# Quantised attention: the spread keys of a sequence lie contiguous in SBUF

### Which function is being tuned?

```python
def _fq(x, delta, zp, n_bits):
    xi = _round_ste(x / delta) + zp
    xq = jnp.clip(xi, 0.0, 2.0 ** n_bits - 1.0)
    return (xq - zp) * delta

def _attn(x, ctx, wq, wk, wv, wo, bo, dq, dk, dv, dw):
    b, n, _ = x.shape
    m = ctx.shape[1]
    q = (x @ wq).reshape(b, n, H, DH).transpose(0, 2, 1, 3)
    k = (ctx @ wk).reshape(b, m, H, DH).transpose(0, 2, 1, 3)
    v = (ctx @ wv).reshape(b, m, H, DH).transpose(0, 2, 1, 3)
    sim = jnp.einsum('bhid,bhjd->bhij', _fq(q, dq, 128.0, 8), _fq(k, dk, 128.0, 8)) * SCALE
    attn = jax.nn.softmax(sim, axis=-1)
    out = jnp.einsum('bhij,bhjd->bhid', _fq(attn, dw, 0.0, 8), _fq(v, dv, 128.0, 8))
    out = out.transpose(0, 2, 1, 3).reshape(b, n, D)
    return out @ wo + bo

h1 = _ln(x, ln1_g, ln1_b)
x = _attn(h1, h1, a1_wq, a1_wk, a1_wv, a1_wo, a1_bo, d_q1, d_k1, d_v1, d_w1) + x
h2 = _ln(x, ln2_g, ln2_b)
x = _attn(h2, context, a2_wq, a2_wk, a2_wv, a2_wo, a2_bo, d_q2, d_k2, d_v2, d_w2) + x
```

### What does the change do?

The tile of spread keys is laid out by slot, sequence, head and key instead of by slot, head, and then sequence and key (self) or key and sequence (77 keys). A sequence's keys of all four heads, and any chunk of them, are then contiguous for both stages. The rounding of the 77-key stage writes its keys in sequence order rather than interleaved. Each spreading DMA writes four runs per partition (one per sequence) where it wrote one.

```diff
-        kbd = sb("kbd", [128, SLOTS, HPG, 4 * M], BF16)
+        kbd = sb("kbd", [128, SLOTS, 4, HPG * M], BF16)
...
         def k_rows(b, j):
-            rows = kbd[KR * j:KR * j + KR, b // 4 % SLOTS, :, :]
-            if own:
-                return rows.rearrange("p i (s m) -> p i s m", s=4)[:, :, b % 4, :]
-            return rows.rearrange("p i (m s) -> p i m s", s=4)[:, :, :, b % 4]
+            return kbd[KR * j:KR * j + KR, b // 4 % SLOTS, b % 4, :]
 
         def k_chunk(b, j, ch):
-            rows = kbd[KR * j:KR * j + KR, b // 4 % SLOTS, :, :]
-            if own:
-                return rows[:, ch, (b % 4) * M:(b % 4 + 1) * M]
-            at = 4 * chunks[ch] + b % 4
-            return rows.rearrange("p i x -> p (i x)")[:, at:at + 4 * (RT - 1) + 1:4]
+            return k_rows(b, j)[:, chunks[ch]:chunks[ch] + RT]
...
-                last = nc.tensor.matmul(S[:, g, 0:COLS].rearrange("p (i m) -> p i m", i=HPG), q_of(b, j),
+                last = nc.tensor.matmul(S[:, g, 0:COLS], q_of(b, j),
                                         k_rows(b, j), start=True, stop=True)
...
                 for i in range(HPG):
-                    sp.dma_start(kbd[i:125 + i:4, s, i, :], kT[i:125 + i:4, g % 2, :]).then_inc(*s_kbd[s].up(16))
+                    sp.dma_start(kbd[i:125 + i:4, s, :, i * M:(i + 1) * M],
+                                 kT[i:125 + i:4, g % 2, :].rearrange("p (r m) -> p r m", r=4)).then_inc(*s_kbd[s].up(16))
...
-                    if own:
-                        out, src = to[:, 0:4 * M], P[:, 0:4 * M]
-                    else:
-                        out = to[:, 0:4 * M].rearrange("p (m s) -> p s m", s=4)
-                        src = P[:, 0:4 * M].rearrange("p (s m) -> p s m", s=4)
-                    nc.vector.tensor_scalar(out, src, ROUND, ROUND, ALU.add, ALU.subtract).then_inc(*s_rnd.up())
+                    nc.vector.tensor_scalar(to[:, 0:4 * M], P[:, 0:4 * M], ROUND, ROUND, ALU.add,
+                                            ALU.subtract).then_inc(*s_rnd.up())
```

### What did one profiled run look like?

How to read it: one execution, slowest core, us unless ns; L and a number is a source line. 1 busy time by engine, 2 the same in 40 slices (tenths; PEclk the granted TensorE clock), 3 DMA queues, 4 the chain that set the end, 5 groups by cost and what they waited for, 6 DMA issues and landing times. The chain is left out here.

```text
span 2023.2 us, 76641 instructions
## 1 busy us (share of the span) xinstructions
PE 1811.9 (90%) x30742; PEld 1380.6 (68%) x30742; DVE 1292.8 (64%) x3255; ACT 1209.6 (60%) x2088; POOL 840.9 (42%) x1817
## 2 busy tenths in 40 slices
PE   0899999858999998799899997999999989999990
PEld 0477777645777776466577774888886767888880
DVE  5699999864788885655467774666651004666658
ACT  0488988843778886323267773666664435666650
POOL 1588888624788874311122222222222222222214
PEclk9999999965899996899889996999999997999995
DMA  6000000000000000000000000000000000000002
GB/s 206 10 12 9 9 11 9 6 1 10 10 11 13 11 11 4 0 0 0 1 2 3 3 3 8 11 11 12 12 12 2 0 0 12 11 11 12 12 9 83
DMA packets 81757, 29.02 MB, mean 14 GB/s; under 512 B 64912, under 2 KB 77264, under 8 KB 81296
## 3 DMA queue, kind: packets, MB, share of 16 engines
q1 hardware_dynamic: 79840, 20.60, 4.7%
q10 hardware_dynamic: 1584, 3.71, 0.5%
HBM read 10.42 MB, written 4.19 MB: 7 GB/s over the span
## 5 line engine op out<-in xcount | busy, mean ns | idle before, releaser
L928 POOL TENSOR_TENSOR cross_kbd<-cross_kT,consts 128x308 f32<-128x308 f32 (+1 forms) x192 | 117.7, 615 | 580.4 <-PE cross_T L718 574.1
L713 PE MATMUL cross_T<-cross_qT,cross_kbd 32*103 32x128 f32 (+1 forms) x4096 | 320.4, 284 | 0.3
L706 PE MATMUL cross_S<-cross_kbd,cross_qT 32*128 32x308 f32 (+1 forms) x1536 | 277.8, 438 | 6.3 <-DVE cross_mx L964 4.9
L713 PEld LDWEIGHTS cross_T<-cross_qT,cross_kbd 32*103 32x103 f32 (+1 forms) x4096 | 236.8, 160 | 1.9 <-ACT cross_mT L841 0.8
L986 DVE TENSOR_REDUCE cross_mx<-cross_S 128x8 f32<-128x616 f32 (+1 forms) x192 | 133.0, 693 | 148.2 <-PE cross_S L706 148.2
L706 PEld LDWEIGHTS cross_S<-cross_kbd,cross_qT 32*128 32x128 f32 x1536 | 119.2, 188 | 117.3 <-issue 111.7
L964 DVE TENSOR_REDUCE cross_mx<-cross_S 128x8 f32<-128x616 f32 (+1 forms) x192 | 132.3, 689 | 92.2 <-PE cross_S L706 89.6
L750 PE MATMUL cross_O<-cross_E,cross_vz 103*32 103x128 f32 (+1 forms) x5120 | 183.5, 279 | 2.6 <-DVE cross_o L1000 2.6
L828 ACT ACTIVATE cross_E<-cross_T 103x768 f32<-103x768 f32 (+1 forms) x192 | 141.7, 738 | 59.9 <-PE cross_T L718 57.4
L1124 PE MATMUL L_ff_H<-L_ff_hT,L_ff_w 128*128 128x512 f32 x384 | 173.0, 601 | 0.0
L505 DVE TENSOR_REDUCE self_mx<-self_S 128x8 f32<-128x1024 f32 x128 | 155.7, 1217 | 5.7 <-PE self_S L207 5.0
(11 more groups left out here) (229 smaller groups left out, 4656.4 us busy)
## 6 DMA issues: line engine op xcount, KB each, us to landing
out<-fin_y SPq DMA_DIRECT2D x16, 256.0 KB, 2.3
cross_vz<-cross_vf SPq DMA_DIRECT2D x64, 38.5 KB
self_kbd<-self_kT SPq DMA_DIRECT2D x64, 32.0 KB, 1.8
cross_kbd<-cross_kT SPq DMA_DIRECT2D x64, 19.2 KB, 1.8
mats<-in_mats ACTq DMA_DIRECT2D x1, 1216.0 KB, 8.9
cross_vz<-cross_vf SPq DMA_DIRECT2D x32, 26.0 KB
cross_vz<-cross_vf SPq DMA_DIRECT2D x32, 25.5 KB
L_ff_w<-in_L_ff_w ACTq DMA_DIRECT2D x3, 256.0 KB, 16.2
```

The lines of the kernel that those rows point to most:

```text
L706: last = nc.tensor.matmul(S[:, g, 0:COLS], q_of(b, j), k_of(b, j), start=True, stop=True)
L713: nc.tensor.matmul(ST[u][0:RT, g, t * N:(t + 1) * N], k_of(b, j)[:, c0:c0 + RT], q_of(b, j), start=(t == 0), stop=False, skip_group_check= ...
```

### How long did it take before?

| | |
|---|---|
| median of 3 runs | 2026.23 us (2016.59 to 2037.35) |
| the profiled execution | 2025.04 us |
| its span | 2023.2 us |
| mean granted TensorE clock | 0.928 |
| PE, busy | 1811.9 us (90%) |
| VectorE, busy | 1292.8 us (64%) |
| ScalarE, busy | 1209.6 us (60%) |
| GpSimd, busy | 840.9 us (42%) |
| the DMA of one spread of 77 keys, and of 128 keys | 19.2 KB, 32.0 KB; both 1.8 us from issue to landing |

### What did the forecast say?

TensorE was taken to bound the 77-key stage. Weights (18 us) and score rows (13 us) relieve it of about 31 us; after waits 25 us count, giving 2001 us, range 1980 to 2023.

### What happened to the run time?

The edit saved 1.2% of the run time.

| | before | after |
|---|---|---|
| median | 2028.4 us (2016.59 to 2037.35, 15 runs) | 2000.26 us (1994.34 to 2017.09, 15 runs) |
| ratio | | 0.9877, 95% interval 0.9853 to 0.9902 |
| the profiled execution, and its span | 2025.04, 2023.2 us | 2016.35, 2014.1 us |

The account below looks back on a forecast made before the run.

Parts of the forecast that it names:

- That TensorE sets the pace of the stage: 77-key stage, steady part: TensorE bounds, busy for all of 60 us; ScalarE, VectorE and GpSimd each busy 48.5 to 49.5.
- The term of the weights: 77-key stage's turned scores: contiguous weight loads start every 43 ns instead of 55; 1536 matmuls x 12 ns is 18 us.
- The term of the score rows: 77-key stage's score rows: contiguous keys save 0.1 us per pair of matmuls, 128 pairs, 13 us.
- The term of the waits: 77-key stage: TensorE's waits for exponentials take back some of about 31 us of relief, leaving 25 us.
- The strongest way to the other side: Spread transfers land late, stalling scores 32 groups by 1 us, TensorE's gain lost: 2055 us; slower by over 1% given 0.05.

### Why was the prediction right?

The time was right: 2001 us predicted, 2000.26 measured. The direction and the stage were right too. The sum behind it was right only in part, and that it met the median to 1 us was luck.

**The main cause.** Loading 103 keys as weights at a stride of four elements took 188 ns at full clock, contiguous 122. A turn is one sequence's step of the pipeline; the stage has 64, and the mean of 49 in its middle is called the steady turn here, the last seven its drain. With the weights alone made contiguous in the kernel before, the steady turn of the 77-key stage fell from 4.79 to 4.61 us, and the drain from 34.0 to 27.7 us. That kernel took 2013.45 us, a ratio of 0.9936 (0.9909 to 0.9962) to the kernel before. The whole change has 4.65 us a turn and 27.7: 49 turns give 7 us and the drain 6, some 13 of the 28 us between the medians. The rest, about as much again, is the clock at the start of the stage, and what moved that is not shown (below).

**That TensorE sets the pace of the stage.** The prediction took this from its busy row, and it held. Before, TensorE was busy for all of 60 us in the steady part, and relief on it moved the pace, where the other engines' work was the same. But a full TensorE row does not say which of its instructions carries the time: taking 126 ns from each score row moved nothing. The Trainium skill, "Perfetto Trace Analysis", section "Identifying the Most-Contended Engine", says that the matmuls' busy share does not show how close TensorE is to its limit, and names the weight loads' share beside it. The trace agrees: the matmuls were at 100% and the weight loads at 47.4 and 47.5 of 60 us in the kernel before and in the one with contiguous score rows alone, and both were lower after the change, 56.7 and 42.2 of 60 us.

**The term of the weights, 18 us by start distances.** The mechanism was right, the size of the relief too small. The prediction set the strided loads' 55 ns from start to start against the 43 ns of the neighbours with contiguous weights; made contiguous, six of them start over 0.21 us, 35 ns each. That is 20 ns for each of 1536, or an estimated 31 us of relief at full clock, of which pace and drain show some 13.

**The term of the score rows, 13 us.** This step failed. The matmuls became as much shorter as estimated (426 to 300 ns), but with this alone the steady turn stayed at 4.79 us, and with the rows alone put back to strided in the changed kernel it was 4.64, as with contiguous ones. Two row matmuls occupy two of TensorE's four groups of 32 rows, and the turned scores behind them go to the other two: in the steady part some of these start 0.01 us after the row matmul. That would hide the length of the row matmul; what the two runs show is that the length did not count.

**The term of the waits, 6 us taken back.** Too small, and the wrong engine: the prediction expected waits for exponentials, which ScalarE makes. Of some 0.5 us of relief a turn (24 turned scores at 20 ns) the pace shows 0.14. A part of the rest went to GpSimd: after the change TensorE waits for it, because it splits the maxima that TensorE has to transpose next. With the bias additions on GpSimd cut to 8 of 128 features the steady turn fell from 4.65 to 4.47 us and those waits vanished. GpSimd is slowed where VectorE's rounding of probabilities runs beside it. The timeline of the changed kernel shows it:

```profile
626.47 0.55 DVE L505 TENSOR_SCALAR cross_pr<-cross_p 103x768 f16<-103x768 f32 x1
626.57 0.53 POOL L463 TENSOR_TENSOR cross_mp<-cross_lr,cross_mp 128x16 bf16<-128x16 f32 x1
...
627.05 0.19 POOL L469 CAST cross_mp<-cross_mx 128x16 bf16<-128x16 f32 x1
627.32 0.22 POOL L471 TENSOR_TENSOR cross_mp<-cross_mx,cross_mp 128x16 bf16<-128x16 f32 x1
627.60 0.23 PE L267 MATMUL cross_O<-identb,cross_mp 128*128 128x128 bf16 x1 [0.55 <-POOL cross_mp L471]
```

The subtraction L463 takes 0.53 us beside the rounding, where the same form at L471 takes 0.22 on its own; two more steps of GpSimd follow it, and TensorE stands for 0.55 us. TensorE stands like this in one turn of four, and that turn takes 5.17 us; with the shorter additions it takes 4.58. From 540 to 720 us, 26 of 77 of these two subtractions took 0.42 us or more in the changed kernel, all of them beside a rounding that began before them or within 0.01 us of them, and ended 0.07 to 0.09 us after it; in the kernel before none of 75 overlapped with a rounding and none took over 0.23. So the change did not only lay GpSimd's work bare, it moved it beside the rounding. The Trainium skill, "SBUF — State Buffer", section "Who interferes with whom", says that VectorE in a two-port mode and GpSimd take a shared pair of ports in turn and that the later one waits. That agrees, if the rounding runs in such a mode, which the trace does not name: L463 began 0.10 us after the rounding and ended 0.08 us after it.

**What the sum did not have: the clock at the start of the stage.** In one profile of the changed kernel TensorE ran at half clock until about 534 us, in another until about 477, and the first seven turns took 45.3 and 29.6 us. Four profiles of the kernel before all have 44.2 to 44.3. This difference is as large as the 15 us between the medians that are still to be told (10 us by the medians of later executions, 2024.36 and 2000.82). A mean granted clock of 0.941 or more, which 13 of 19 executions of the changed kernel had and none of 37 of the kernel before, points the same way. The mean counts the drain too: with the weights alone contiguous the first seven turns took 44.8 us and the mean was 0.932, against 44.3 us and 0.928 before. But lowered by these 0.004 the bar is met by only one of the 37.

That the change brings full clock early is not shown: with the weights alone contiguous none of 8 executions had a mean of 0.941 or more, with both reads contiguous 3 of 7, with the rows alone 3 of 10, the changed kernel with strided rows 6 of 12, and with less work on GpSimd 4 of 4. Which part decides it, or whether a shift of the stage's beginning does, stays open. The prediction came to the measured median because too little for the weights, too much for the rows, too little for the waits and nothing for the clock happened to add up to it.

**The drain.** The prediction counted all turns alike. Of the drain's 6.3 us some 4 are the clock: with the rows alone contiguous and the weights strided it took 30.0 us, because the clock stayed full until 2 us before its end; with contiguous weights it was 27.6 or 27.7 in all six profiles. So some 2 us of it are the weights' own, and either contiguous read was enough to keep the clock up; why is not shown.

**The strongest way to the other side**, late transfers in small pieces, did not come: they landed in 1.9 us instead of 1.8, and the list of waits in the steady part has none for them.

### What carries over to other kernels?

Where TensorE is full, look at the start-to-start distance of the instructions and not at their lengths: a strided weight load stood in the way of what came behind it, a strided moving operand cost the pace nothing. Before counting a relief, look at which engine is next in line and how its own instructions stretch beside others; here GpSimd, 83% busy before, took back a part of it. In a kernel whose executions spread over 20 us, compare the pace of a steady turn, which repeated within 0.03 us, and look for the rest in the granted clock. A sum that comes out right can still be made of errors that cancel: check each term by a change of its own.

### What did the runs show of the hardware?

At half clock contiguous data brought nothing. The instructions on the spread keys in a stretch at half clock, before and then after:

```profile
L215 PEld LDWEIGHTS cross_T<-cross_qT,cross_kbd x120: 166/188/190, 484.2 to 517.7; 32*103 32x103 bf16 x120
L207 PE MATMUL cross_S<-cross_kbd,cross_qT x20: 432/433/434, 485.8 to 514.5; 32*128 32x308 bf16 x20
```

```profile
L208 PEld LDWEIGHTS cross_T<-cross_qT,cross_kbd x150: 154/199/207, 486.4 to 529.2; 32*103 32x103 bf16 x150
L200 PE MATMUL cross_S<-cross_kbd,cross_qT x28: 423/433/434, 484.6 to 529.0; 32*128 32x308 bf16 x28
```

Only at full clock did contiguous data bring 122 ns against 188 and 300 against 426: the strided reads took nearly as long at full clock as at half. Turns at half clock were alike before and after: 6.98, 7.31, 6.70, 6.98 us and 6.95, 7.29, 6.65, 6.93.

TensorE's granted clock stood at half, 1.2 of 2.4 GHz, for some 20 to 80 us from about 455 us on, after the thin end of the stage ahead (TensorE busy for 2.1 to 3.4 us of the 10 from 450 us on). In the first profile of each kernel its matmul row was full from 480 us on, and full clock came at about 522 us before and 534 after. In the drain the clock fell at about 775 us in the kernel before, with work still to do; the engines over the next 10 us, before and then after:

```profile
780.00:790.00 10.00, 10.00 (x180) 8.38 (x176) 4.16 (x12) 7.04 (x12) 4.62 (x14) 0.50 0.01 3
```

```profile
780.00:790.00 10.00, 7.20 (x199) 5.57 (x188) 5.45 (x19) 7.17 (x13) 6.29 (x16) 1.00 0.01 2
```

The last turned scores start at 801.8 us before and at 791.4 after: the faster kernel ended its drain nearly at full clock, the slower one took 5.4 to 5.7 us for three of its last turns, where with the clock up (the rows alone contiguous) the same turns took 4.1 to 4.4.
